# A semaphore of their own for the expert weights of one layer, and its first norm ahead of the wait for the small loads

## The diff under test

`gu` and `dn` raise a new semaphore `late_in` instead of `w_in`; `w_in` is waited for at 16 * 5, and TensorE waits for `late_in` directly before the tile loop. On VectorE the statistics and the norm of the first batch stand ahead of the wait for `w_in`, and the cast of `tri` behind it. The loads keep their order, their queue and their time of issue.

```diff
-            N_W = 16 * 7
+            N_W = 16 * 5
-            TOTAL = {"w_in": 16 * 7, "l_ps": B, ...
+            TOTAL = {"w_in": 16 * 5, "l_ps": B, ...
@@ __init__
-                self.bT_ok, self.b_in = s("bT_ok"), s("b_in")
+                self.bT_ok, self.b_in, self.late_in = s("bT_ok"), s("b_in"), s("late_in")
@@ sync
-                                (self.bu, A[n + "_bu"]), (self.bd, A[n + "_bd"]), (self.gu, A[n + "_gu"].rearrange("p (a c) f -> p a (c f)", c=2)), (self.dn, A[n + "_dn"])):
+                                (self.bu, A[n + "_bu"]), (self.bd, A[n + "_bd"])):
                     sp.dma_start(to, src).then_inc(self.w_in, 16)
+                for to, src in ((self.gu, A[n + "_gu"].rearrange("p (a c) f -> p a (c f)", c=2)), (self.dn, A[n + "_dn"])):
+                    sp.dma_start(to, src).then_inc(self.late_in, 16)
                 sp.wait_ge(self.bT_ok, 2)
@@ tensor
                 pe.wait_ge(self.slot_ok, B + 1)
 
+                pe.wait_ge(self.late_in, 32)
+
                 def turn_x(i, q):
@@ vector
                 v.memset(self.one16, 1.0)
-                v.wait_ge(self.w_in, self.N_W)
                 ch = Chain(v, self.chain)
-                v.tensor_copy(self.trib, self.tri)
-                ch.link(v.memset(self.cum[:, 0, :], 0.0))
                 XNb = lambda b: self.XN[:, b * T:(b + 1) * T, :]
                 self.norm.stats(v, ch, 0)
+                ch.link(v.memset(self.cum[:, 0, :], 0.0))
                 self.norm.apply(v, 0, to=XNb(0))
+                v.wait_ge(self.w_in, self.N_W)
+                v.tensor_copy(self.trib, self.tri)
                 small = [P, T, E1]
```

More of the change, by code:

```diff
@@ L1961, in build @@
             ROWS = 2 * S
-            N_W = 16 * 7
+            N_W = 16 * 5
             CHAINED = [0]
             TAIL = ARENA - 4 * B * T - 4 * T * D
-            TOTAL = {"w_in": 16 * 7, "l_ps": B, "z_ok": 0, "z_out": 0, "r_ps": B, "slot_ok": B + 1, "scat": 32 * B * T,
+            TOTAL = {"w_in": 16 * 5, "l_ps": B, "z_ok": 0, "z_out": 0, "r_ps": B, "slot_ok": B + 1, "scat": 32 * B * T,
                      "xt_ps": NT, "xt_sb": NT, "gu_ps": NT, "sx": NT, "sg_ok": NT, "hx_ok": NT, "ht_ps": NT,
```

## The program it belongs to

```python
x = x + _L1_ffn_ref(_layernorm(x), router_weight, gate_up_proj, gate_up_proj_bias, down_proj, down_proj_bias)

def _L1_ffn_ref(hidden_states, router_weight, gate_up_proj, gate_up_proj_bias, down_proj, down_proj_bias):
    E, K, INTER, ALPHA, LIMIT = 16, 2, 128, 1.702, 7.0
    x = hidden_states.reshape(-1, h)
    topk_w, topk_i = jax.lax.top_k(x @ router_weight, K)
    topk_w = jax.nn.softmax(topk_w, axis=-1)
    scores = jnp.einsum('tk,tke->te', topk_w, one_hot(topk_i))
    gu = jnp.einsum('th,ehf->tef', x, gate_up_proj) + gate_up_proj_bias
    gate, up = jnp.minimum(gu[..., ::2], LIMIT), jnp.clip(gu[..., 1::2], -LIMIT, LIMIT)
    act = (up + 1.0) * gate * jax.nn.sigmoid(gate * ALPHA)
    out = jnp.einsum('tei,eih,te->th', act, down_proj, scores)
    return out + jnp.einsum('te,eh->th', scores, down_proj_bias)
```

## Where the time went without the edit

| | before |
|---|---|
| three executions, us | 3642.05, 3639.84, 3631.92 |
| median, us | 3639.84 |
| profiled execution: its own time / its span, us | 3634.47 / 3632.4 |
| mean granted clock of TensorE | 0.899 |
| PE / DVE / ACT / POOL busy, share of the span | 82% / 60% / 45% / 20% |
| chain that ended last: PE, DVE, ACT, issue, POOL, DMA | 66%, 14%, 8%, 4%, 4%, 2% |

### Its profile

How to read it: one execution, slowest core, us unless ns; L and a number is a source line. 1 busy time by engine, 2 the same in 40 slices (tenths; PEclk the granted TensorE clock), 3 DMA queues, 4 the chain that set the end, 5 groups by cost and what they waited for, 6 DMA issues and landing times.

```text
span 3632.4 us, 45076 instructions
## 1 busy us (share of the span) xinstructions
PE 2986.7 (82%) x14840; PEld 1572.2 (43%) x14841; DVE 2161.7 (60%) x4712; ACT 1641.6 (45%) x3036; POOL 744.3 (20%) x982
## 2 busy tenths in 40 slices
PE   6999996890976778759999965689999987798998
PEld 2343332440865645423333324334444436664555
DVE  7777774679343655577787743476666635552223
ACT  3766665377321123327666641366666541321221
POOL 3222210000010543354432101311222001002003
PEclk8999998995977589969999987799999997799999
DMA  5223220012012223343332201132222101412113
GB/s 160 68 74 95 69 71 27 1 76 98 1 55 95 76 88 97 105 119 88 86 112 69 71 16 41 54 100 69 61 67 69 54 18 48 149 64 73 41 38 109
DMA packets 179400, 260.67 MB, mean 72 GB/s; under 512 B 26681, under 2 KB 145762, under 8 KB 178562
## 3 DMA queue, kind: packets, MB, share of 16 engines
q1 hardware_dynamic: 165634, 221.37, 20.0%
q0 software_dynamic: 13568, 36.72, 3.3%
HBM read 169.81 MB, written 87.39 MB: 71 GB/s over the span
## 4 chain that ended last, share of the span: by engine, by line
PE 66%; DVE 14%; ACT 8%; issue 4%; POOL 4%; DMA 2%; SPq 1%; POOLq 0%; DVEq 0%; ACTq 0%
PE psB L662 9%; PE psS L646 8%; PE psB L616 7%; PE psS L2599 4%; PE psB L702 3%; ACT arena L794 3%; PE psS L2105 2%; DVE arena L1072 2%; DVE arena L1856 2%; PE psB L2620 2%; PE psS L1350 2%; PE psS L1632 2%; PE psS L616 2%; ACT arena L831 2%; PE psS L702 2%
## 5 line engine op out<-in xcount | busy, mean ns | idle before, releaser
L794 ACT ACTIVATE arena<-psS 128x512 f32<-128x512 f32 x1536 | 875.3, 601 | 585.5 <-PE psS L646 579.3
L1072 DVE TENSOR_REDUCE arena<-psB 128x1 f32<-128x512 f32 x1196 | 794.9, 686 | 327.9 <-PE psB L616 318.3
L646 PE MATMUL psS<-arena 103*128 103x512 bf16 x1536 | 591.2, 388 | 34.2 <-ACT arena L794 25.4
L616 PE MATMUL psB<-arena 101*128 101x512 bf16 x1196 | 473.2, 397 | 99.4 <-ACT arena L788 40.7
L662 PE MATMUL psB<-arena 128*32 128x512 f32 x3072 | 416.2, 615 | 4.7 <-ACT arena L794 4.7
L616 PEld LDWEIGHTS psB<-arena 101*128 101x128 bf16 x1196 | 117.0, 98 | 370.0 <-DVE arena L1072 198.8
L1072 DVE TENSOR_REDUCE arena<-psS 128x1 f32<-128x512 f32 x340 | 233.0, 685 | 74.0 <-PE psS L616 71.4
L646 PEld LDWEIGHTS psS<-arena 103*128 103x128 bf16 x1536 | 149.6, 98 | 221.7 <-ACT arena L794 141.3
L858 POOL TENSOR_TENSOR arena<-arena 128x256 bf16<-128x256 f32 x176 | 110.9, 662 | 576.0 <-ACT arena L831 544.6
L213 POOL TENSOR_TENSOR rstd<-lnA,nhalf 128x4 f32<-128x4 f32 x48 | 49.4, 1029 | 801.6 <-DVE lnA L170 595.2
L2599 PE MATMUL psS<-arena 128*128 x312 | 146.3, 612 | 22.2 <-ACT arena L2697 21.9
(11 more groups left out here) (533 smaller groups left out, 5200.5 us busy)
## 6 DMA issues: line engine op xcount, KB each, us to landing
scr_k<-arena SPq DMA_DIRECT2D x48, 384.0 KB, 4.0
arena<-scr_k SPq DMA_DIRECT2D x96, 192.0 KB, 3.2
arena<-scr_k SPq DMA_DIRECT2D x288, 64.0 KB, 2.9
scr_q<-arena SPq DMA_DIRECT2D x48, 384.0 KB, 3.0
arena<-scr_q SPq DMA_DIRECT2D x96, 192.0 KB, 2.8
arena<-scr_q SPq DMA_DIRECT2D x288, 64.0 KB, 2.7
scr_y<-arena SPq DMA_DIRECT2D x119, 128.0 KB, 1.7
arena<-in_ctxT SPq DMA_DIRECT2D x16, 512.0 KB, 4.0
```

Source lines behind the costliest of these rows:

```text
L616: pe.matmul(self.MB[m % len(self.MB)], self.QS[0:MAXROW, h, t * P:(t + 1) * P], self.KS[0:MAXROW, h, :], start=True, stop=True).then_inc(s ...
L646: pe.matmul(psS[:, n % self.NB, :], self.KS[0:self.USED, h, k * P:(k + 1) * P], self.QS[0:self.USED, h, :], start=True, stop=True).then_in ...
L794: a.activation(self.ring[:, self.slot[at], :], psS[:, n % self.NB, :], ACT.Exp).then_inc(self.s_exp, 1)
L1072: v.tensor_reduce(self.nm[:, t, h:h + 1], self.MB[m % len(self.MB)], AXX, ALU.max, negate=True).then_inc(self.a_max, 1)
```

## Timing with the edit

Faster: a run takes 0.64% less time than it did.

| | before | after |
|---|---|---|
| median of seven executions, us | 3639.84 (3631.92 to 3645.62) | 3614.50 (3608.52 to 3625.44) |
| profiled execution: its own time / its span, us | 3634.47 / 3632.4 | 3613.28 / 3611.3 |
| mean granted clock | 0.899 | 0.901 |

The ratio is 0.9936, with a 95% interval of 0.992 to 0.9951: 18 to 29 us faster, 23 us in the middle; the medians differ by 25 us. The median of before is the same over its first three executions and over all seven.

A forecast was written before the change was run, and what follows sets the result against it. The prediction took the layer's start to be bound by a load, the down weights. First transposes move from 1177.8 to 1158.6, 19.2 us earlier; 3639.8 - 19 = 3621, predicted as 3620 us, range 3607 to 3630.

The forecast's parts named there:

- What bounds the start: Start of the top-two expert layer: a load binds, not an engine; VectorE idles 19.01 us until the down weights land.
- Small loads in 1.8 us: Layer's start: the last small load, the down bias, issued at 1155.03, is there at about 1156.8 by the median load.
- The norm covers that wait: Layer's start: the first batch's norm needs no load, runs 1153.7 to about 1158.6, covering the small loads; transposes 19.2 us earlier.
- Everything behind follows: Behind the first transposes: no work added, everything follows this chain, so 19 us come off the end.
- The clock stays low: Routing: TensorE's clock expected low again; if raised earlier, up to 1.6 us per batch, some 11 us in all, extra.
- The size: Whole program: 3639.8 - 19 = 3621 us, predicted as 3620, range 3607 to 3630; faster 0.84.
- feared loss of 10 us to the clock in later stages: Later stages: the shift places them worse against the clock, costing 10 us; about 3631, no measurable gain (within 0.3%: 0.13).

## Afterwards

### Why the prediction was right

**The main cause.** Two large loads, 6 MB together, raised the same semaphore as five small ones, and TensorE and VectorE waited for the sum at the start of the layer. The last of them landed 19 us after VectorE had run out of work, though its bytes were read only in the layer's loop over tiles, more than 100 us later. With a semaphore of their own the wait for them ended long before anyone came to it. The layer went from 373.3 to 353.7 us, 19.6 us less, and the program by a ratio of 0.9936 (0.992 to 0.9951).

**What bounds the start: right.** The prediction read from the timeline that both engines stood until the down weights landed (VectorE 19.01 us of idle time, released by that load). With the change and TensorE's wait for these weights put back to an early place, behind the first batch's logits, 5.0 us of the layer were lost again, and 8.60 us of TensorE's idle time were ended by that same load.

**Small loads in 1.8 us: right.** The prediction took the small loads to be in 1.8 us after their issue. They were issued ahead of the large ones on the same queue and landed in 1.6 to 1.8 us, as before; TensorE was released by the down bias 3.6 us after the first load was issued. The Trainium skill, "DMA: Bandwidth & Descriptors", section "Queues, rings and completion order", says that each DMA engine consumes a queue's descriptors in ring order. The trace agrees: what was issued ahead of 6 MB didn't wait for them.

**The norm covers that wait: right.** The prediction had the first batch's norm run while the small loads were landing, with the transposes right behind it. Statistics started right behind the memsets, and the first transposes came 5.29 us after the layer's first load instead of 24.61, 19.32 us earlier; the prediction's sum was 19.2. The two parts do not add up, as they hide behind one another: the semaphore alone moved the transposes up by 16.0 us, the norm ahead alone by 4.9 us, both together by 19.3.

**Everything behind follows: right.** After the first transposes the layer lasted 348.7 us before and 348.4 us with the change, and the layers behind it 2105.9 us both times. The large loads landed up to 1.4 us later after their issue than before, but 108 us ahead of the loop that reads them, and they slowed nothing meanwhile: 298 matmuls took 69.4 us in 90 us of routing in both traces.

**The clock stays low: right here, but its reason stays open.** The prediction expected TensorE's clock to stay low through the routing (the layer's first stage, batch by batch), as TensorE still idled at the layer's start and in each batch. Through the routing the granted clock was 0.50 before and after, and the logits of a batch took 3.60 us, although TensorE's idle time at the layer's start fell from 22 to 6 us. But the kernel with the norm ahead alone, whose idle time at the layer's start was still 21.7 us, met the higher clock in a batch in the middle (1.97 us for its logits) and was 1.9 us shorter behind its first transposes. And with TensorE's wait put back behind the first logits the sixth of eight batches met it (1.96 us), and the last, which met it in every other trace, did not (3.60 us). So where the clock rises is not a matter of the idle time at the layer's start only; the runs leave the reason open.

**The size: inside the range, and somewhat larger than the sum.** About 20 us were forecast from a median of 3639.84, and 23 (18 to 29) were measured. The traces carry 19.6 us of it. A second measurement of the same kernels gave 23 us again (18 to 28). The trace that the sum was read from was of an execution of 3634.47 us, 5 us under the median that the sum was taken off. Outside the changed layer, one and the same program differs by 6 us between two traces (3257.6 and 3263.3 us). Whether the last 3 to 4 us are that scatter is not settled: three traces of the kernel before and five of changed ones have the same mean there within 1 us, but they are not of median executions. The feared loss of 10 us to the clock in later stages did not show: behind the layer these traces have 2107.1 us on the mean before and 2107.7 us with a changed kernel.

### What to carry to other kernels

Here the waiters of a counted semaphore, which waited for the sum of all its loads, were released by the slowest of them (in by 16.7 us after its issue, the small ones by 1.6 to 1.8 us). So loads are best grouped by who reads them first, not by the layer they belong to: in the trace such a group shows as an engine's long idle time that ends with a load whose tile the next instructions don't read. The Trainium skill, "DMA: Bandwidth & Descriptors", section "Rules for kernel authors", has the rule to issue a DMA early, compute, and wait on its semaphore late; here issuing early was already done, and waiting late was worth 15.9 us of the layer by itself. Split the wait before moving work ahead of it: the norm moved ahead gave only 3.7 us more behind the split, by running beside the wait for the small loads.

### What the runs showed of the hardware

A small transfer issued behind the large loads was held up by them. In before the store of the transposed biases and the load that waits for it:

```profile
1173.73 0.32 SPq L2031 DMA_DIRECT2D scr_b<-arena  x1
...
1175.83 0.34 SPq L2033 DMA_DIRECT2D arena<-scr_b  x1
```

The store (16 KB) was issued when all loads had landed, and its load followed 2.1 us later. With the change it was issued at 1156.32, behind the 6 MB of weights, and that load came at 1172.67, 16.4 us later, 0.2 us after the last weights had landed. In the three other traces with a semaphore of its own for the weights this store landed 16.1 to 16.2 us after its issue, again 0.1 to 0.2 us after the last weights; in the three other traces without it, 1.9 to 2.2 us after its issue. Whether it was the order on the one queue that held the store, or the DMA engines that it shares with the weights, no run tells apart. Here it cost nothing, as the biases are read only in the loop over tiles; a small transfer needed sooner would have come as late.
